# A graph attention layer: one packed register value for each step, no gathers of padding tiles, and the one-hot matrix of the sums taken from the spread matmul

**Trace summary.** One profiled execution on the slowest core, in us unless ns is written; L12 is line 12 of the kernel. 1 busy time (PEld: TensorE's weight loads), 2 busy tenths in 40 slices (PEclk: granted clock), 3 DMA queues, 4 the chain that ended last, 5 costly groups with the idle time before them and its releaser, 6 DMA issues.

```text
span 1501.9 us, 27819 instructions
## 1 busy us (share of the span) xinstructions
PE 1247.2 (83%) x5888; PEld 927.3 (62%) x5889; DVE 953.5 (63%) x2599; ACT 829.5 (55%) x2419; POOL 928.9 (62%) x1043
## 2 busy tenths in 40 slices
PE   7956777877787778887888879888768999999998
PEld 6835555655665656766767667677524676666765
DVE  7655556656666767787878778788896243242342
ACT  3655556656666766776767678777646212212111
POOL 4667777777777777777777677777573333232231
PEclk9968989899899999999999899999989999999999
DMA  9855556566666665665666566666402000000000
GB/s 280 298 156 151 149 147 154 151 150 154 151 154 159 156 153 142 157 158 151 164 151 155 141 148 165 145 151 164 109 1 64 14 21 21 14 24 17 17 25 17
DMA packets 128315, 183.94 MB, mean 122 GB/s; under 512 B 29379, under 2 KB 102996, under 8 KB 128212
## 3 DMA queue, kind: packets, MB, share of 16 engines
q0 software_dynamic: 37888, 106.55, 28.2%
q10 hardware_dynamic: 48444, 44.82, 11.8%
q1 hardware_dynamic: 41912, 31.87, 6.9%
HBM read 163.05 MB, written 20.51 MB: 122 GB/s over the span
## 4 chain that ended last, share of the span: by engine, by line
PE 38%; issue 17%; DVE 14%; POOL 12%; DMA 9%; ACT 4%; DVEq 4%; ACTq 1%; SPq 1%; POOLq 0%
POOL work L656 11%; PE bank L1254 11%; PE bank L1244 11%; DMA work<-table,idx 9%; PE bank L1062 8%; DVE work L1431 4%; DVEq L388 3%; PE bank L967 2%; ACT work L765 2%; PE bank L1144 1%; DVE acc L1438 1%; DVE work L1410 1%; DVE work L1567 1%; DVE work L1422 1%; DVE acc L1560 1%
## 5 line engine op out<-in xcount | busy, mean ns | idle before, releaser
L656 POOL DMA_INDIRECT work<-table,idx x784 | 743.0, 948 | 256.5 <-issue 228.6
L1062 PE MATMUL bank<-work 128*128 128x264 f32 x1952 | 534.9, 422 | 113.3 <-DVE work L1431 112.6
L1062 PEld LDWEIGHTS bank<-work 128*128 128x128 f32 x1952 | 387.4, 205 | 201.6 <-issue 126.6
L765 ACT ACTIVATE work<-iota_f,dl 128x128 f32<-128x128 f32 x976 | 312.0, 391 | 53.4 <-issue 19.0
L1431 DVE TENSOR_TENSOR work<-work,bank 128x1024 f32<-128x1024 f32 x244 | 297.4, 1219 | 25.6 <-ACT bank L781 17.6
L941 ACT ACTIVATE work<-bank,work 128x512 f32<-128x512 f32 (+1 forms) x104 | 68.7, 661 | 267.1 <-PE bank L1244 266.7
L779 ACT ACTIVATE work<-work 128x32 f32<-128x32 f32 x244 | 55.6, 228 | 266.1 <-DVE work L1424 257.2
L1438 DVE TENSOR_TENSOR acc<-acc,bank 128x264 f32 x244 | 103.7, 425 | 140.1 <-issue 100.5
L773 ACT ACTIVATE work<-work,ones 128x512 f32<-128x512 f32 x244 | 172.5, 707 | 0.1
L1254 PE MATMUL bank<-work 128*128 128x256 f32 (+1 forms) x784 | 171.9, 378 | 0.0
L1244 PE MATMUL bank<-xT,work 128*128 (+1 forms) x416 | 170.6, 568 | 0.9 <-DVE work L1637 0.9
(11 more groups left out here) (225 smaller groups left out, 1441.0 us busy)
## 6 DMA issues: line engine op xcount, KB each, us to landing
work<-dst_rows ACTq DMA_DIRECT2D x244, 128.0 KB
work<-table,idx POOLq DMA_INDIRECT x784
table<-work SPq DMA_DIRECT2D x12, 528.0 KB, 4.8
xn_d<-acc SPq DMA_DIRECT2D x6, 1024.0 KB, 6.9
work<-xn_d ACTq DMA_DIRECT2D x24, 256.0 KB, 4.0
work<-in_x_dram ACTq DMA_DIRECT2D x24, 256.0 KB
out_dram<-work SPq DMA_DIRECT2D x48, 128.0 KB, 1.7
acc<-in_x_dram SPq DMA_DIRECT2D x4, 1024.0 KB, 10.0
```

What stands on the lines that cost most here:

```text
L656: pool.indirect_dma_start(out=gath[:, QUAD * j + t, :], out_offset=None, in_=table[:, :], in_offset=bass.IndirectOffsetOnAxis(ap=idx[:, BO ...
L765: last = act.activation(away[1][:, t, :], iota_f[:], ACT.Abs, bias=dl[:, bass.ds(QUAD * q + t, 1)], scale=-1.0)
L1062: last = pe.matmul(bank[SUMS[j % 2]][:, 0:ROW], oh[j % 4][:, t, :], wgt[j % 2][:, t, :], start=(t == 0), stop=(t == QUAD - 1))
```

**Old kernel.**

| | us |
|---|---|
| median of 3 runs | 1508.78 (1505.99 to 1514.21) |
| profiled execution, its own time | 1504.04 |
| its span in the profile | 1501.9 |
| busy in the span: PE, DVE, ACT, POOL | 1247.2, 953.5, 829.5, 928.9 |
| 200 to 300 us: PE, DVE, ACT, POOL busy | 76.03, 63.07, 62.01, 75.63 |
| 900 to 1000 us: PE, DVE, ACT, POOL busy | 86.22, 83.53, 78.09, 71.17 |
| 1300 to 1400 us: PE, DVE, ACT, POOL busy | 100.00, 32.89, 20.05, 28.37 |

**Reference program.**

```python
e = leaky_relu(a_src[src] + a_dst[dst], 0.2)          # 8 heads
e_exp = exp(e - segment_max(e, dst)[dst])
denom = segment_sum(e_exp, dst)
gnn = segment_sum((e_exp / denom[dst])[:, :, None] * h[src], dst) + bias
x = x + gnn + linear_attention(layernorm(x))
x = x + moe(layernorm(x))
```

**Modification.** Three things. (1) The three register values of a step are packed into one number, which VectorE takes apart with masks and shifts. The padding tiles of the last lot (two of 784) are not gathered. (2) `parts` gets 128 more columns for each block, an identity matrix, written by GpSimd in seven copies between those of `keep`; the spread matmul so has 176 columns, writes a pair of banks (`joint`) and yields the one-hot of the edges beside the three parts. ScalarE copies it to `oh` with one activation; `dl`, its transposes and the four Abs activations go. The next spread matmul waits for that copy instead of the reduction. (3) The pair of banks takes the place of one of the two banks for sums: they all go to bank 0, and each waits for the add of the one before.

```diff
-            return [(v[3 * t], v[3 * t + 1], v[3 * t + 2] & 255) for t in range(n)]
+            return [(x & (PLACES - 1), (x >> 14 & SLOTS - 1) * LOT, x >> 16 & 255) for x in v]
...
+        aside = joint[:].rearrange("p (t k) -> p t k", t=QUAD)[:, :, 0:ASIDE]
...
+            def eyes(a, b):
+                pool.tensor_copy(partv[:, a:b, PART:ASIDE], ident[:].unsqueeze(1).broadcast_to([P, b - a, P])).then_inc(eyes_made, 1)
...
+            eyes(0, 7)
             deviation(6)
...
-            for g in range(6, QUADS + 1):
+            for g in range(6, QUADS):
                 keep(g)
+                eyes(7 * (g - 5), 7 * (g - 4))
+            keep(QUADS)
...
-                    for t in range(QUAD):
+                    for t in range(QUAD - (PAD_TILES if isinstance(g, int) and BODY * g + QUAD * j + QUAD == ET else 0)):
...
-            def one_hot_far(q):
-
-                if after(q, 1):
-                    act.wait_ge(oh_made, q)
-                for t in range(QUAD):
-                    last = act.activation(away[1][:, t, :], iota_f[:], ACT.Abs, bias=dl[:, bass.ds(QUAD * q + t, 1)], scale=-1.0)
-                last.then_inc(away_made, 1)
-
             def one_hots(q, j):
 
-                act.wait_ge(away_made, q + 1)
+                act.wait_ge(ads_made, q + 1)
                 if after(q, 4):
                     act.wait_ge(summed, q - 3)
-                act.activation(oh[j % 4], away[1], ACT.Relu, bias=ones[:, 0:1], scale=-1.0).then_inc(oh_made, 1)
+                act.copy(oh[j % 4], aside[:, :, PART:ASIDE]).then_inc(oh_made, 1)
...
-                    if there(q + 4):
-                        one_hot_far(q + 4)
                     if there(q + 2):
                         p_of(q + 2, j + 2)
-                    if there(q + 4):
-                        one_hots(q + 4, j)
+                    if there(q + 3):
+                        one_hots(q + 3, j + 3)
...
-            def turn_rows():
-                pe.wait_ge(setup_dve, 13)
-                pe.wait_ge(srci_made, 1)
-                for c in range(SC):
-                    last = pe.transpose(bank[(4, 7)[c // 4]][:, c % 4 * P:c % 4 * P + P], rows_f[:, c, :], ident[:])
-                last.then_inc(rows_turned, 1)
...
                 pe.wait_ge(oht_made, q + 1)
                 if after(q, 1):
-                    pe.wait_ge(ads_made, q)
+                    pe.wait_ge(oh_made, q)
                 for t in range(QUAD):
-                    last = pe.matmul(bank[4][:, 48 * t:48 * t + 48], oht[j % 2][:, t, :], parts[:, bass.ds(b, 48)], start=True, stop=True)
+                    last = pe.matmul(aside[:, t, :], oht[j % 2][:, t, :], parts[:, bass.ds(b, ASIDE)], start=True, stop=True)
                 last.then_inc(ad_made, 1)
 
             def sum_up(q, j):
                 pe.wait_ge(oh_made, q + 1)
                 pe.wait_ge(den_put, q + 1)
                 pe.wait_ge(weighed, q + 1)
-                if after(q, 2):
-                    pe.wait_ge(added, q - 1)
+                if after(q, 1):
+                    pe.wait_ge(added, q)
                 for t in range(QUAD):
-                    last = pe.matmul(bank[SUMS[j % 2]][:, 0:ROW], oh[j % 4][:, t, :], wgt[j % 2][:, t, :], start=(t == 0), stop=(t == QUAD - 1))
+                    last = pe.matmul(bank[SUMS][:, 0:ROW], oh[j % 4][:, t, :], wgt[j % 2][:, t, :], start=(t == 0), stop=(t == QUAD - 1))
                 last.then_inc(summed, 1)
...
-            then(dve.tensor_sub(rows_f, rows_i, b128.unsqueeze(2).broadcast_to([P, SC, P])))
-            dve.tensor_copy(dlb, rows_f).then_inc(dlb_made, 1)
-            dve.wait_ge(rows_turned, 1)
-            dve.tensor_copy(dl[:, 0:512], bank[4][:])
-            dve.tensor_copy(dl[:, 512:SW], bank[7][:, 0:SW - 512]).then_inc(dl_made, 1)
+            dve.tensor_sub(dlb, rows_i, b128.unsqueeze(2).broadcast_to([P, SC, P])).then_inc(dlb_made, 1)
```

More of the change, by code:

```diff
@@ L59 @@
 KW = 256
+PLACES = 1 << 14
 SC = KW * QUAD // P
@@ L62 @@
 SRC = -(-ET // P)
+PART = 48
+ASIDE = PART + P
+EYES = 7
 SLOTS = 4
@@ L67 @@
 CL = EP // CH
-SUMS = (0, 1)
+SUMS, KQ = 0, 1
 ADS_AT = 0
@@ L84 @@
 PAD_DST = NP - 1
-assert STEPS == 4 * BODIES and NT % 16 == 1 and PAIRS % 3 == 0 and CL % 16 == 0 and NG16 % 2 == 1 and KW >= STEPS + 4
+PAD_TILES = ET - -(-EDGES // P)
+assert STEPS == 4 * BODIES and NT % 16 == 1 and PAIRS % 3 == 0 and CL % 16 == 0 and NG16 % 2 == 1 and KW >= STEPS + 4 and NB * ROW < PLACES and SLOTS == 4 and (SLOTS * NQ + SLOTS) * PLACES <= 1 << 24 and PLACES <= NT * ROW + C * NP - ROW
 def gps_layer(nc, x, src, dst, gW, g_as, g_ad, g_bias, wq, bq, wk, bk, wv, bv, wo, bo, Wr, br, W1, b1, W2, b2,
@@ L95, in sem @@
             return ctx.enter_context(nc.semaphore(name))
[L97 to L102, removed]
+        bank = [ctx.enter_context(nc.psum_tensor(f"bank{i}", [P, 512], F32)) for i in range(4)]
+        joint = ctx.enter_context(nc.psum_tensor("joint", [P, 1024], F32))
+        bank += [joint[:, 0:512], joint[:, 512:1024]]
+        bank += [ctx.enter_context(nc.psum_tensor(f"bank{i}", [P, 512], F32)) for i in (6, 7)]
+        held = sb("held", [P, NT * ROW + C * NP])
+        acc, xT = held[:, 0:NT * ROW], held[:, NT * ROW:]
+        xTv = xT.rearrange("p (c n) -> p c n", c=C)
         accx = acc[:, 0:NT * D].rearrange("p (n f) -> p n f", f=D)
@@ L106, in gps_layer @@
         aav = aa[:].rearrange("p (n k) -> p n k", k=24)
-        parts = sb("parts", [P, NT * 48], BF16)
-        partv = parts[:].rearrange("p (n k) -> p n k", k=48)
+        parts = sb("parts", [P, NT * ASIDE], BF16)
+        partv = parts[:].rearrange("p (n k) -> p n k", k=ASIDE)
         ident = sb("ident", [P, P])
@@ L125, in gps_layer @@
         wrs = sb("wrs", [P, C, EXPERTS])
-        brow_aa, of_step = sb("brow_aa", [1, KW], I32), sb("of_step", [1, 3 * KW], I32)
-        block_at, lot_at, lot_in = (of_step[:, 0:3 * KW].rearrange("a (n k) -> a n k", k=3)[:, :, k] for k in range(3))
+        brow_aa, of_step = sb("brow_aa", [1, KW], I32), sb("of_step", [1, KW], I32)
         lot_out = sb("lot_out", [1, NQ], I32)
-        dl = sb("dl", [P, SW])
         srci = sb("srci", [P, ET], I32)
@@ L136, in gps_layer @@
         flag = sb("flag", [1, 1], I32)
-        WORK = 16272
+        WORK = 15144
         work = sb("work", [P, WORK])
@@ L224, in gps_layer @@
         stored = [sem(f"table_stored{i}") for i in range(2)]
-        rows_turned, dl_made, srci_made, shift_dve, shift_pe, sm_ready, shift_ready = (sem(n) for n in ("rows_turned", "dl_made", "srci_made", "shift_dve", "shift_pe", "sm_ready", "shift_ready"))
+        srci_made, shift_dve, shift_pe, sm_ready, shift_ready = (sem(n) for n in ("srci_made", "shift_dve", "shift_pe", "sm_ready", "shift_ready"))
         gen_dve, gen_pe, gen_pool, gen_dma, gen_copy, gen_got, gen_put, gen_scan, gen_done = (
@@ L235, in gps_layer @@
         added = sem("added")
-        et_made, el_made, away_made, dlb_made, dst_rows_out = (
-            sem(n) for n in ("et_made", "el_made", "away_made", "dlb_made", "dst_rows_out"))
+        et_made, el_made, dlb_made, dst_rows_out = (
+            sem(n) for n in ("et_made", "el_made", "dlb_made", "dst_rows_out"))
         dlr_in = [sem(f"dlr_in{j}") for j in range(4)]
@@ L388, in places_of @@
             v = nc.values_load_multi_w_load_instructions(
-                of_step[0:1, bass.ds(3 * k, 3 * n)], engines=[mybir.EngineType.DVE], min_val=0, max_val=NB * ROW,
-                skip_runtime_bounds_check_because="a block's place, a lot's place and a lot's number plus one")[1]
-            return [(v[3 * t], v[3 * t + 1], v[3 * t + 2] & 255) for t in range(n)]
+                of_step[0:1, bass.ds(k, n)], engines=[mybir.EngineType.DVE], min_val=0, max_val=(SLOTS * NQ + SLOTS - 1) * PLACES + NB * ROW,
+                skip_runtime_bounds_check_because="a lot's number plus one, its slot and a block's place")[1]
+            return [(x & (PLACES - 1), (x >> 14 & SLOTS - 1) * LOT, x >> 16 & 255) for x in v]
         def steps_of_lots(k, n):
@@ L666, in _ @@
             gathers(0, 0, range(2, 4))
-            with pool.Fori(0, NG16 // 2) as u:
+            with pool.Fori(0, NG16 // 2 - 1) as u:
                 gathers((2 * u + 1, u), 1)
                 gathers((2 * u + 2, u + 1), 0)
+            gathers(NG16 - 2, 1)
+            gathers(NG16 - 1, 0)
             def add_xa(g):
@@ L807, in kv_h1 @@
                 act.wait_ge(phi_made, r + 1)
-                act.activation(ea[:, 0:w * D], bank[5][:, 0:w * D], ACT.Exp)
-                act.activation(bank[5][:, 0:w * D], bank[5][:, 0:w * D], ACT.Relu).then_inc(k_out, 1)
+                act.activation(ea[:, 0:w * D], bank[KQ][:, 0:w * D], ACT.Exp)
+                act.activation(bank[KQ][:, 0:w * D], bank[KQ][:, 0:w * D], ACT.Relu).then_inc(k_out, 1)
             def att_h0(r, w=2):
@@ L816, in att_h0 @@
                     sl = slice(m * 2 * P, m * 2 * P + n)
-                    act.activation(ea[:, sl], bank[5][:, sl], ACT.Exp, bias=bqs[:, m:m + 1])
```

(55 more changed lines are left out.)

18 lines of the change are left out of this document (8 added, 10 removed).

**Effect.** The kernel now needs 1.2% less time.

The changed kernel takes 1490.93 us (median of 4 runs, 1489.44 to 1493.40) against 1511.49 us (4 runs, 1505.99 to 1515.64) of the kernel before on the same chip: ratio 0.9875, 95% interval 0.9851 to 0.9899. Over all later runs the kernel before has a median of about 1510 us and spreads from 1501 to 1517. The two profiled executions, 1504.04 and 1490.49 us, are 13.5 us apart; the one of before lies about 6 us under its kernel's median.

A forecast was written before the change was run, and what follows sets the result against it. GpSimd's gathers were taken to bound the edge loop. Buffer waits -7, gathers -2.5, last steps -1 and setup before the loop +2 gave about -8.5 us, so 1500 us, range 1488 to 1515.

The forecast's parts named there:

- The frame: Edge loop, about 83 to 1092 us: runs at the pace of GpSimd's 784 gathers, 980 us; first three quarters stay as they are.
- The border at about 850 us: Edge loop: until about 850 us GpSimd hardly waits; later it waits 12.6 us for buffers.
- The two padding gathers: GpSimd in the edge loop: two row gathers fewer, -2.5 us.
- The late buffer waits of GpSimd: Edge loop after about 850 us: 13 waits, 12.6 us, about 9 us without normal issue; -7 of these 9 us.
- The last steps: Last steps of the edge loop: -1 us.
- The seven copies ahead of the loop: GpSimd before the edge loop: perhaps a microsecond each, of which 0 to 3 us may show; +2 us in the sum.
- Behind the loop: After the edge loop: nothing changes.
- A reading that was off: VectorE, four steps: 1.46 us register loads, 1.31 us issue; perhaps 1 us saved, 0.5 us back for sixteen more register operations.
- the late limit: Late edge loop: waits go through VectorE's register loads and issue, and ScalarE's four distance activations, 1.28 us, ahead of the exponentials.
- The strongest way to a slower kernel: Late edge loop: ring through one pair of banks adds 0.3 us over some 70 steps, plus copies: near 1525 us; slower 0.14.

**Why the prediction was partly right.**

The time, 1490.9 us, lay in the stated range (1488 to 1515 us), but 9 us under the likeliest case of 1500 us. Against the runs of the kernel before that were taken with it (1511.5 us) the gain was 20.6 us, where 8.5 us were forecast.

**The main cause.** In the second stage of the edge loop (about 590 to 1060 us, where the queries of the linear attention are hooked in) the steps, and not the gathers, set the pace of the kernel before. They fell behind the gathers until, from about 843 us on, buffers came free late and GpSimd waited for them, 12.6 us in 13 waits. The change made these steps fast enough for GpSimd's gathers to run on without waiting. The stage took 455.6 instead of 469.3 us, and GpSimd's gathers, first to last, 984.1 instead of 995.4 us. With half of the gathers left out the same stage took 465.5 us before, hardly less than in the full kernel, and 440.3 us after the change: the changed kernel could be faster still, and the gathers hold it.

**The frame was right.** The prediction took GpSimd's gathers as what paces the first three quarters of the edge loop, so that no saving of the other engines shows there. With half of the gathers left out in both kernels, the kernel before took 1416.5 us and the changed one 1357.0 us: the steps are shorter by 59.5 us in all, of which about 20 us reach the full kernel. The first stage of the loop (about 130 to 560 us) took 429.2 and 431.6 us in the two full kernels, although its steps alone would need 347.6 and 322.2 us. The border at about 850 us was right too: from 645 to 830 us three turns of the second stage's loop took 185 us before and 183 us after, the next three 181.5 and 171.9 us.

**The terms of the sum, by the two traces.** The two padding gathers were put at 2.5 us and gave that (two of 784, 1.25 us each). The late buffer waits of GpSimd were to shrink by 7 of 9 us and shrank by all 9: from 12.6 us in 13 waits to 2.4 us in 8, which is only the normal gap between two gathers. Over the whole loop the waits gave 8.8 us, as one of them, between the two stages, grew from 1.5 to 4.7 us. The last steps gave 0.8 us (forecast 1). The seven copies ahead of the loop were put at plus 2 us and cost nothing on the path: each takes 0.93 us, but the first gather started at 83.2 us instead of 83.0, since it waits for the store of the table. Behind the loop, where nothing was to change, the trace is 1.4 us shorter. Together this makes the 13.3 us between the two spans, where 8.5 us were forecast.

**The mis-sized step: the size was taken from one execution.** The sum took its waits from one profiled execution, 1504.0 us, and subtracted them from a median of 1508.8 us. Over all its runs the kernel before has a median of about 1510 us and spreads from 1501 to 1517 us; the changed kernel spreads only from 1489 to 1493. So about 7 us of the 20.6 us lie between that execution and the medians, and there is no trace of them. Why the runs vary was not settled.

**A reading that was off.** The prediction counted 1.46 us of register loads and 1.31 us of issue for four steps, and 1 us saved less 0.5 us for the added register operations. In the trace the two belong to one instruction of 2.73 us. It became 0.97 us, so the load alone saved 1.8 us. With half of the gathers a body of four steps fell by 1.0 us (14.10 to 13.08): the added masks and shifts took part of it back.

**The mechanism was missed in part.** The prediction gave as the late limit VectorE's register loads and the 1.28 us of Abs ahead of the exponentials. Both were in the path, but four things went into the second stage's 13.7 us. How they divide it was not measured.

- Stops for code. At each of six turns of a loop of four bodies, ScalarE stood still for about 3 us in the kernel before, 19.0 us in all, released by nothing but its own issue. In the changed kernel the stops are gone, and the packets of instruction code in the profile fell from 57 to 26. ScalarE's loop had become shorter (185 instead of 313 instructions in the compiled program), but it also starts 114 instructions earlier and has no Abs; no run took the stops away alone, so which of these removed them, and what they cost apart from Abs, is not shown. The line was in the trace before the prediction ("ACT work L765 <- issue: 6.1, 2, 3.1", two waits of 3 us) and was passed over for the bigger sums.
- TensorE's clock. Behind most stops the granted clock fell from 2.4 to 1.2 GHz for 3 to 10 us, and the eight matmuls of a sum took up to 3.9 instead of 2.0 us. In the second stage the clock stood at the lower level for 37.5 us before and 6.8 us after the change. Ten slow sums stand in the chain of waits before, 15 us more than at full clock, and one after, 1.4 us more. That is as much as the stage gained, yet it isn't enough by itself: the kernel with the one-hots alone had the lower clock there for only 17.1 us, and the stage took 466.2 us.
- Register loads. With half of the gathers, loading one packed value instead of three for each step took the kernel from 1416.5 to 1378.0 us. In the full kernel, with VectorE's code well placed, the packed value and the two gathers alone took 1497.8 us, about 12 us under before; the one-hots from the spread matmul then gave the last 7 us, and with them ScalarE's stops went.
- The place of VectorE's code. The packed value with its gathers alone took 1504.3 us, and VectorE then stopped six times for 5.5 to 6.0 us. The same kernel with three semaphore increments moved off VectorE ahead of the loop took 1497.8 us and had none of these stops. The changed kernel with three increments more took 1521.2 us, 30 us more and slower than before, with 34.3 us of such stops and 56 instead of 26 instruction packets. That the changed kernel lies on the good side of this edge is an accident of the setup code that it dropped.

Taken apart as they stood, the parts fall short of the whole: the registers and gathers alone gave 0.31% (interval 0.07% to 0.56%), the one-hots with the single bank for sums alone 0.27% (0.05% to 0.48%), both 1.25% (1.01% to 1.49%). Most of the gap is VectorE's stops: with its code three places earlier the first part gave 0.80% (0.58% to 1.01%), and 0.80% and 0.27% add up to 1.07%, so that what is left of the gap is within the noise. With half of the gathers the one-hots alone gave nothing, 1414.5 against 1416.5 us.

The Trainium skill (Runtime: NRT & Kernel Launch, section "Instruction fetch mechanics") says that an engine's instruction memory is refilled in blocks of 16 KiB and, for most engines but not TensorE, holds two, and that a taken branch whose target isn't among those held forces a fetch by DMA before execution goes on. The traces agree: around two turns of the loop, where only ScalarE stopped, the kernel before moved 8 packets, 0.07 MB, of instructions, about 33 KB a turn, which by the Trainium skill's block size is an estimate of two such blocks; and VectorE's stops went as soon as the same 371 instructions lay three places earlier. Where exactly the blocks begin in the final program was not measured.

**The strongest way to a slower kernel.** It was named as the ring of spread matmul, reduction and copy, with the single bank for sums, and 1525 us. The ring does cost: with half of the gathers and the packed value, the first stage took 322.2 us with it and 313.4 us without. That is 8.8 us over 24 bodies, 0.4 us a body, and the gathers hide it. A kernel of 1521.2 us did come out, but by another cause, the place of VectorE's code. A stop of VectorE costs more than its own length there: late in the loop a turn of 16 steps took 63.5 to 64.1 us instead of 56.8 to 57.9, up to 7 us for 5.1 us of added stop. The rest fits the clock, as the sum behind each stop took 3.7 to 3.9 instead of 2.0 us. Without the new one-hots and with two banks for sums the same stops added only 3 us to the whole second stage by the traces; ScalarE stopped at the same turns in those kernels, and whether that, the longer lead of the one-hots or the second bank hides them was not tested.

**What to carry to other kernels.**

When one engine paces a loop, take its work away for one run: the pace of the rest then shows what each part of a change is worth, and what stays hidden. Look in the timeline for idle time that ends in "issue" at the turn of a loop and count the instruction packets of the page; a few microseconds at each turn can outweigh the arithmetic saved. Look there at TensorE's granted clock as well, since a stop can cost more than its own length. Before a part is judged by a run of it alone, see whether it shifted the code of a loop.

**What the runs showed that was not expected.**

- Three semaphore increments ahead of VectorE's loop moved the kernel from 1490.9 to 1521.2 us, with six stops of 5.3 to 6.0 us at its turns.
- ScalarE's stops at the turn of its loop were about 3 us each, and were gone in both kernels with the shorter loop; each stop went with about four or five instruction packets (8 packets around two turns, with stops on both engines 16; 30 to 32 packets for six stops over the whole run).
- Behind a stop TensorE's granted clock fell to 1.2 GHz (0.53 over 6.8 us, after 6.1 us in which TensorE stood idle), and the eight matmuls of the next sum took 3.89 instead of 2.02 us.
- One instruction of VectorE that loads twelve register values, for four steps, took 2.73 us in every kernel, one that loads four took 0.97 us. The sixteen further mask and shift operations of a body take 0.04 us each in the trace.
- With half of the gathers and neither part of the change, every fourth body of the first stage took 15.8 instead of 14.1 us, and in each of these the granted clock stood at 1.2 GHz for 3.4 us. In the other three kernels with half of the gathers no body is stretched like that.
